# Two experts' first half placed beside the second half's attention

### Which function is being tuned?

```python
h = _layer_norm(x, ln1_g, ln1_b)
qkv = h @ w_qkv                      # 16 heads of 8, causal attention
...
x_resid = x + o @ w_o
moe_in = _layer_norm(x_resid, ln2_g, ln2_b)
xf = moe_in.reshape(N, D)            # a core: N = 4 x 100, D = 128
probs = jax.nn.softmax(xf @ w_gate, axis=-1)
top_w, top_i = jax.lax.top_k(probs, 2)
top_w = top_w / top_w.sum(-1, keepdims=True)
out = jnp.zeros_like(xf)
for e in range(8):                   # w1[e]: 128 x 512, w2[e]: 512 x 128
    gate_e = jnp.sum(jnp.where(top_i == e, top_w, 0.0), axis=-1)
    he = jax.nn.gelu(xf @ w1[e] + b1[e])
    out = out + gate_e[:, None] * (he @ w2[e] + b2[e])
return out.reshape(B, S, D) + x_resid
```

### What does the change do?

The products of experts 0 and 1 are cut into two halves of 200 tokens, one for each pair; a list `pieces` holds all products in their new order. The first pair's half (8 inner products, 8 activations, 16 outer products) is issued inside the last 16 steps of the attention. For this the first pair's moe_in is turned at step 4 into a bank of the scores, and copied by ScalarE to the first half of xfT. The second pair's half follows after the logits; the gates' exponential stands between the activations of expert 0 and expert 1 there. The turning of the gates moves from expert 3 to expert 4 (GATED).

```diff
-    GATED = 3
+    GATED = 4
     BACK = 5
+    HALVED = 2
...
+    pieces = [(e, t, g * GT, GT) for g in range(GROUPS) for e in range(HALVED) for t in range(FT)]
+    pieces += [(e, t, 0, NT) for e in range(HALVED, E) for t in range(FT)]
+    HALF = HALVED * FT
+
+    def pieces_until(e, g):
+
+        return (HALF * g + (e + 1) * FT) if e < HALVED else HALF + (e + 1) * FT
...
# TensorE
                     stage(a.plus(1), i)
+                    if a.n == GROUPS:
+                        first_experts(i)
+
+                def first_experts(i):
+
+                    if i == 4:
+                        pe.wait_ge(inputs, 1)
+                        pe.wait_ge(exp_done, GROUPS * UNITS)
+                        for b in range(GB):
+                            ins = nc.tensor.transpose(s_ps[0][:, b * S:b * S + S], moe_in[:, b, :], sh.ident[0:S, 0:S])
+                        ins.then_inc(first_turned, 1)
+                    if i == 6:
+                        pe.wait_ge(experts_loaded, EXPERT_LOADS)
+                        pe.wait_ge(first_read, 1)
+                        pe.wait_ge(o_out, GROUPS * QUARTERS)
+                        for j in range(FT):
+                            inner(j)
+                    if i == 11:
+                        for j in range(FT, HALF):
+                            inner(j)
+                        pe.wait_ge(t_out, GROUPS * UNITS)
+                        for e in range(HALVED):
+                            outer(e, 0)
...
                 def inner(i):
-                    e, t = i // FT, i % FT
+                    e, t, c0, n = pieces[i]
                     after(pe, h_act, i - 3)
-                    nc.tensor.matmul(h_ps[i % 4][:, 0:NT], w1[:, e, t * P:t * P + P], xfT[:, :], start=True, stop=True
+                    nc.tensor.matmul(h_ps[i % 4][:, c0:c0 + n], w1[:, e, t * P:t * P + P], xfT[:, c0:c0 + n], start=True, stop=True
                                      ).then_inc(h_mm, 1)
...
                 turn_inputs()
                 logits()
-                for e in range(E + 1):
+                for i in range(HALF, 2 * HALF):
+                    inner(i)
+                for e in range(HALVED):
+                    outer(e, 1)
+                for e in range(HALVED, E + 1):
...
                         for t in range(FT):
-                            inner(e * FT + t)
-                    if e > 0:
-                        outer(e - 1)
+                            inner(HALF + e * FT + t)
+                    if e > HALVED:
+                        for g in range(GROUPS):
+                            outer(e - 1, g)
...
# ScalarE
+                    if a.n == GROUPS:
+                        first_experts(i)
                     stage(a.plus(1), i)
 
+                def first_experts(i):
+
+                    if i == 5:
+                        act.wait_ge(first_turned, 1)
+                        nc.scalar.copy(xfT[:, 0:GT], s_ps[0][:, 0:GT]).then_inc(first_read, 1)
+                    if i == 8:
+                        activate(0)
+                        activate(1)
+                    if i == 11:
+                        for j in range(2, HALF):
+                            activate(j)
...
-                nc.scalar.copy(xfT[:, :], J[0][:, 0:NT]).then_inc(out[0], 1)
+                nc.scalar.copy(xfT[:, GT:NT], J[0][:, GT:NT]).then_inc(out[0], 1)
+                for i in range(HALF, HALF + FT):
+                    activate(i)
                 act.wait_ge(shifted_ready, 1)
                 nc.scalar.activation(p["exps"][:, :, :], p["shifted"][:, :, :], ACT.Exp).then_inc(exps_ready, 1)
-                for e in range(E):
+                for i in range(HALF + FT, 2 * HALF):
+                    activate(i)
+                for e in range(HALVED, E):
```

More of the change, by code:

```diff
@@ L1817, in moe_ffn @@
         h_mm, h_act = sem("h_mm"), sem("h_act")
+        first_turned, first_read = sem("first_turned"), sem("first_read")
         y_mm, y_out = sem("y_mm"), sem("y_out")
@@ L1980, in turn_inputs @@
                     pe.wait_ge(out[0], GATES0["inputs"])
-                    turn_tokens(0, moe_in, B).then_inc(mm[0], 1)
+                    for b in range(GB, B):
+                        ins = nc.tensor.transpose(J[0][:, b * S:b * S + S], moe_in[:, b, :], sh.ident[0:S, 0:S])
+                    ins.then_inc(mm[0], 1)
                 def logits():
@@ L1999, in inner, with outer @@
                 def inner(i):
-                    e, t = i // FT, i % FT
+                    e, t, c0, n = pieces[i]
                     after(pe, h_act, i - 3)
-                    nc.tensor.matmul(h_ps[i % 4][:, 0:NT], w1[:, e, t * P:t * P + P], xfT[:, :], start=True, stop=True
+                    nc.tensor.matmul(h_ps[i % 4][:, c0:c0 + n], w1[:, e, t * P:t * P + P], xfT[:, c0:c0 + n], start=True, stop=True
                                      ).then_inc(h_mm, 1)
-                def outer(e):
+                def outer(e, g):
                     after(pe, y_out, e - 1)
-                    pe.wait_ge(h_act, (e + 1) * FT)
-                    for b in range(B):
+                    pe.wait_ge(h_act, pieces_until(e, g))
+                    for b in range(g * GB, g * GB + GB):
                         for t in range(FT):
@@ L2012, in outer @@
                                                    start=(t == 0), stop=(t == FT - 1))
-                    ins.then_inc(y_mm, 1)
+                    if g == GROUPS - 1:
+                        ins.then_inc(y_mm, 1)
                 pe.wait_ge(mw.loaded, mw.LOADS)
@@ L2098, in activate @@
                         after(act, y_mm, e - 1)
-                    nc.scalar.activation(act_h[i % (2 * FT)][:, :], h_ps[i % 4][:, 0:NT], ACT.Gelu_apprx_tanh,
+                    nc.scalar.activation(act_h[(e % 2) * FT + t][:, c0:c0 + n], h_ps[i % 4][:, c0:c0 + n], ACT.Gelu_apprx_tanh,
                                          bias=b1[:, e, t:t + 1]).then_inc(h_act, 1)
@@ L2117, in _ @@
                     for t in range(FT):
-                        activate(e * FT + t)
+                        activate(HALF + e * FT + t)
             @block.vector
```

### What did one profiled run look like?

How to read it: one execution, slowest core, us unless ns; L and a number is a source line. 1 busy time by engine, 2 the same in 40 slices (tenths; PEclk the granted TensorE clock), 3 DMA queues, 4 the chain that set the end, 5 groups by cost and what they waited for, 6 DMA issues and landing times. The chain is left out here.

```text
span 699.5 us, 14459 instructions; the slowest of 8 cores (691.8 to 699.5 us)
## 1 busy us (share of the span) xinstructions
PE 617.6 (88%) x5125; PEld 373.7 (53%) x5125; DVE 462.5 (66%) x1366; ACT 392.7 (56%) x1005; POOL 139.2 (20%) x197
## 2 busy tenths in 40 slices
PE   5569999999998699999955899999999987996996
PEld 3324455555554466666631355556555545654875
DVE  4458878778783388888886777787777705554122
ACT  3403767677677377777730265666666653873341
POOL 3210101101011177677630010010000005400000
PEclk9856999999999899999975599999999996996999
DMA  5999478397596600000002113905900007000000
GB/s 133 160 200 122 79 137 113 91 113 161 135 122 124 76 3 1 1 2 1 2 1 70 27 43 98 119 5 129 119 2 1 3 1 217 24 2 0 1 1 12
DMA packets 32791, 46.37 MB, mean 66 GB/s; under 512 B 12350, under 2 KB 19654, under 8 KB 32720
## 3 DMA queue, kind: packets, MB, share of 16 engines
q1 hardware_dynamic: 30760, 44.67, 36.6%
q10 hardware_dynamic: 1960, 0.79, 0.8%
HBM read 34.74 MB, written 10.31 MB: 64 GB/s over the span
## 5 line engine op out<-in xcount | busy, mean ns | idle before, releaser
L904 ACT ACTIVATE x_probs<-x_exp_ps 128x400 f32<-128x400 f32 (+1 forms) x384 | 183.9, 505 | 97.2 <-PE x_exp_ps L764 90.8
L736 PE MATMUL x_max_ps<-x_k_st,x_q_st 96*100 96x512 bf16 (+1 forms) x384 | 158.5, 425 | 21.9 <-DMA x_q_st<-x_q_dram 16.5
L973 DVE CUSTOM_DVE_ANT_0 x_piece_masked<-x_max_ps,x_mask_q 100x512 bf16<-100x512 f32 (+1 forms) x192 | 118.9, 657 | 39.0 <-PE x_max_ps L736 36.0
L976 DVE TENSOR_REDUCE x_max_parts<-x_max_ps 100x1 f32<-100x512 f32 (+1 forms) x192 | 115.6, 653 | 34.2 <-PE x_max_ps L736 31.9
L764 PE MATMUL x_exp_ps<-x_q_st,x_k_st 102*128 102x200 bf16 (+1 forms) x768 | 130.4, 253 | 7.4 <-ACT x_probs L904 5.4
L764 PEld LDWEIGHTS x_exp_ps<-x_q_st,x_k_st 102*128 102x128 bf16 (+1 forms) x768 | 70.3, 100 | 65.1 <-ACT x_probs L904 21.1
L736 PEld LDWEIGHTS x_max_ps<-x_k_st,x_q_st 96*100 96x100 bf16 x384 | 49.8, 130 | 76.8 <-DVE x_max_parts L976 23.6
L778 PE MATMUL x_o_ps<-x_probs,x_v 128*18 128x200 f32 x1536 | 84.4, 336 | 1.6 <-ACT x_probs L904 1.6
L760 PE MATMUL x_exp_ps<-x_mask_k,ident_bf 128*128 128x400 bf16 x192 | 65.7, 342 | 3.7 <-ACT x_probs L904 3.7
L648 POOL TENSOR_TENSOR x_k_parts<-x_k_rest,x_k_parts 128x512 bf16<-128x512 f32 (+1 forms) x24 | 26.3, 1102 | 155.1 <-ACT x_k_parts L889 155.1
L895 ACT ACTIVATE x_q_st<-x_misc,row_side 6x400 bf16<-6x400 f32 x32 | 17.1, 580 | 64.5 <-PE x_misc L744 64.5
(11 more groups left out here) (253 smaller groups left out, 972.7 us busy)
## 6 DMA issues: line engine op xcount, KB each, us to landing
x_k_st<-x_k_dram SPq DMA_DIRECT2D x42, 361.0 KB, 13.4
x_k_dram<-x_k_parts SPq DMA_DIRECT2D x24, 361.0 KB, 5.6
x_ctx_raw<-in_ctx SPq DMA_DIRECT2D x8, 704.0 KB
x_k_st<-x_k_dram SPq DMA_DIRECT2D x12, 180.5 KB, 8.7
x_q_st<-x_q_dram SPq DMA_DIRECT2D x42, 50.0 KB, 2.3
moe_w<-in_L_ffn_w SPq DMA_DIRECT2D x1, 2048.0 KB, 10.2
x_q_dram<-x_q_par SPq DMA_DIRECT2D x7, 150.0 KB, 2.2
cell_Wq<-in_L_ffn_Wq SPq DMA_DIRECT2D x1, 384.0 KB
```

The lines of the kernel that those rows point to most:

```text
L736: nc.tensor.matmul(max_ps[i % 3][0:S, 0:w], q_st[r][0:SPLIT, h // 2, (h % 2) * S:(h % 2) * S + S], k_st[r][0:SPLIT, h // 2, c0:c0 + w], st ...
L904: nc.scalar.activation(probs[i % (2 * GROUP)][0:k, :], exp_ps[i % 2][0:k, 0:4 * S], ACT.Exp, scale=SCALE).then_inc(xs.exp_out, 1)
L973: nc.vector.tensor_tensor_reduce(piece_masked[:, i % 2, 0:w], piece, mask_q[:, c0:c0 + w], 1.0, LEAST, ALU.add, ALU.max, max_parts[:, h, j ...
L976: nc.vector.tensor_reduce(max_parts[:, h, j:j + 1], piece, AX_X, ALU.max).then_inc(xs.max_out, 1)
```

### How long did it take before?

| | us |
|---|---|
| median of 3 runs | 701.68 (700.92 to 703.19) |
| the profiled execution | 701.21 |
| its span, slowest core (4) | 699.5 |
| spans of the eight cores | 691.8 to 699.5 |
| TensorE (PE) busy | 617.6 (88%) |
| VectorE (DVE) busy | 462.5 (66%) |
| ScalarE (ACT) busy | 392.7 (56%) |
| GpSimd (POOL) busy | 139.2 (20%) |

### Did it help?

The kernel now needs 1.2% less time.

The changed kernel took 693.79 us (median of 4 runs, 693.38 to 696.37), the kernel before 701.50 us in the same comparison (4 runs, 700.92 to 703.19): a ratio of 0.9884, 95% interval 0.9839 to 0.9928. The profiled execution took 693.38 us, its spans run from 684.4 to 691.7 us.

The account below looks back on a forecast made before the run. TensorE, busy without a break from 640 us, sets the end. Terms -6.2 + 1.3 - 2.5 + 1.3 + 1.0 = -5.1, with another 0.7 for turn and logits -5.8 us: 695.9 us, between 692.8 and 699.5.

Parts of the forecast that it names:

- 6.2 us leave the busy stretch: TensorE from 640 us to the last outer products: half of experts 0 and 1 done early removes 6.2 us.
- The turn of the second pair's tokens for the experts slips by 1.3 us: Turn at 637.27 us: chain delayed about 0.5 us, then 4.9 us of work in a 4.2 us gap; +1.3 us.
- The clock gives 2.5 us: TensorE from 640 to 651 us, clock 0.77 before: the fuller gap keeps it up, saving 11 x 0.23 = 2.5 us.
- the turn and logits at a better clock 0.7 us: After the gap: the halved turn, and logits at a better clock, give another 0.7 us.
- The two loads around the gates' exponential hold up TensorE by 1.3 us: ScalarE's order Exp, Gelu, Exp, Gelu: the pair of loads delays expert 1's second outer products by about 1.3 us.
- The first load, ahead of the first Gelu: ScalarE's table load of 1.28 us before the first early activation: should be hidden, costing nothing.
- Doubled weight loads cost 1 us: TensorE products of experts 0 and 1: weights loaded twice for halved columns, about 1 us added.
- The strongest way to the other side: Clock falls to 0.50 at about 631.9 and stays; turn slips 6.5 us, load adds 1.3; about 704 us; slower: 0.06.

### Why was the prediction right, and which terms were off?

Main cause of the 7.7 us: one expert's worth of TensorE work, half of each of experts 0 and 1, 6.2 us at the pace of the trace, left the stretch in which TensorE sets the end, and filled a gap in which it had stood idle; and because the gap is full, TensorE's clock stays, on six of eight cores, at 2.4 GHz where it had fallen to 1.2 GHz (granted clock 0.50) for 13 to 14 us. Two added table loads on ScalarE take 1.9 us back. These parts were measured on the stretch from the last copy of the head outputs to the last addition, which is 66.7 us before and 59.5 us after on six of eight cores:

- With the early work kept but experts 0 and 1 computed again in full afterwards, so that nothing is moved, the stretch is 63.8 us: the full gap, its clock and the shorter turn are worth 2.9 us. How much of that is the clock alone was not parted; with one expert halved instead of two, a core that kept the clock took 60.7 us and seven that lost it 63.4 to 63.9 us, so the clock can be most of it.
- With the gates' exponential replaced by a copy, so that the two loads fall away, it is 57.6 us: they cost 1.9 us.
- What is left is the moved work: 63.8 - 57.6 = 6.2 us. That is a difference of two runs, in one of which the loads cost nothing and in the other of which they are gone; it agrees with half the products of two experts by their own rows (672.69 - 666.50 = 6.19 us an expert).

So 66.7 - 2.9 - 6.2 + 1.9 = 59.5 us; this sum closes by itself, and the check on it is the 6.19 us. On the two cores where the clock fell in the first part of the gap, the stretch is 61.1 us. The mean gain of the eight cores is 6.8 us, and the remainder of the 7.7 us is not explained by the change: cores reach this place up to 7.5 us apart, in both kernels.

Point by point:

- *6.2 us leave the busy stretch*: right, to a tenth.
- *The turn of the second pair's tokens for the experts slips by 1.3 us, 0.5 because the first four early products delay the chain up to the norm, the rest because 4.9 us of early work overrun a gap of 4.2 us*: this step failed. On the cores that kept the clock the turn begins 9.6 to 9.7 us behind the last copy of the head outputs, and before it did so after 9.2 (the slowest core) to 9.7 us, so it slips by 0.5 us at most and 0.2 us in the mean. Both costs were there: those four products delay the chain by 0.4 us (Wo's products begin 4.3 us behind that copy, and 3.9 us with the four moved behind them, at full clock), and the overrun is 0.8 us (with half the early work, the turn waits for the norm and begins 8.9 us behind the copy). What the forecast left out is that the chain up to the turn became shorter by about 1 us in the mean (0.4 + 0.8 - 0.2): half of that is Wo's products, which take 0.68 us for 1.17 at the better clock; on most cores part of the turns ahead of them had run at half clock, too, but the rest was not parted.
- *The clock gives 2.5 us, and the turn and logits at a better clock 0.7 us*: right in mechanism, and in sum (3.2 us forecast, 2.9 us measured), though it is dealt out otherwise. On core 2 the way from the turn to the first inner product shrinks by 1.35 us (2.83 to 1.48 us), and the four groups of inner products behind it, 6.92 us before, take 5.46 us in the run in which nothing is moved: about 1.5 us, not 2.5. The forecast took the clock from the slowest core, where it came back latest.
- *The two loads around the gates' exponential hold up TensorE by 1.3 us*: right in mechanism, under-sized; the wait is 1.65 us, and leaving the loads out gives 1.9 us. The first load, ahead of the first Gelu, is hidden as forecast: it ends at 629.12 us on core 2, the first activation waits for TensorE until 629.91.
- *Doubled weight loads cost 1 us*: this step failed too; the term stood in the sum without a row behind it. A group of four instructions on 200 tokens takes 0.67 us up to the next at full clock (639.08 to 639.75), one on 400 takes 1.34 us (632.48 to 633.82 in the run in which nothing is moved): half the columns cost half the time, so that the added loads cost nothing that shows.
- *The strongest way to the other side, a clock that falls and stays, so that the kernel ends at about 704 us*: it fell on two cores of eight, but did not stay. In the 4 us in which the first early products ran there, the granted clock was 0.59 and 0.63 in the mean; Wo's products behind them ran at full clock again (0.68 us), and it cost those cores 1.6 us, not 8.

The two failed steps were costs that were not paid, 2.1 us together (1.1 of the slip, 1.0 of the weight loads); the loads were 0.6 us dearer, and the clock with the shorter turn gave 0.3 us less. That makes 7.0 us in place of the 5.8 forecast; a core that kept the clock gained 7.2 us, and one that lost it early 5.6 us. That the total came within 2.1 us is in part luck: it also holds the time at which the slowest core reaches the place, 1.9 us earlier in the profile after.

The Trainium skill, in "TensorE: Matmul & The Clock Gate", section "What's actually happening", says that the array's clock is gated by how busy the engine has lately been, with the slower rate as its resting state. The trace agrees in the main: the granted clock is 1.00 through the filled gap on six cores and 0.50 through the empty one; on the other two it was 0.59 and 0.63 in the mean of 4 us in which TensorE was busy for 3.58 us. The Trainium skill says in "ScalarE: Activation LUTs", section "What ACT_TABLE_LOAD costs", that a load takes about 1283 ns and a drain about 1380 ns more for each switch. The load agrees (1.28 us in every row); the drain shows in no row here, since the load on core 5 begins 0.02 us after the last activation (641.04 to 641.06 us) and the exponential 0.01 us after the load (642.34 to 642.35 us).

### What carries over to other kernels?

Work that is moved out of a busy stretch into an idle one paid twice on TensorE here: its own time, 6.2 us, and with the gap the clock that had been at half for whatever came next, up to 2.9 us. How well the gap was filled went with the second part: with half as much work moved (one expert halved), an idle time of 1.90 us was left, and seven of eight cores lost the clock and took about 2.9 us longer than the eighth. When such work delays a chain, price the chain at the clock it will have and not at the one it had: 0.5 us for Wo's products alone was left out by that here. Where moved work brings functions of ScalarE into a new order, count the table loads and what waits behind them: two of them took back 1.9 of the 9.1 us here.

### What was not expected of the hardware?

- The granted clock differs between cores that run the same program in the same execution: after the change it stays at 1.00 on six cores and is at half for 3 to 4 us on two. Which cores do so differs between runs (1 and 5 after the change; 1, 5 and 7 with nothing moved; 1, 3 and 5 without the gates' exponential). What decides it was not tried.
- With one expert halved, a gap of 1.90 us ahead of the turn was followed by the half clock on seven cores and not on the eighth, with the same instructions in the same order.
- Halving a float32 product's columns from 400 to 200 at full clock halved its time, though its weights of 128 columns are loaded as often for half as many columns (0.67 against 1.34 us for four instructions).
